# A graph network's second convolution: ScalarE makes the parts of its packs, the last node tile comes in halves, the last scatter is short

### What is the reference?

```python
def _mean_aggr(h, src, dst, num_nodes):
    msgs = h[src]
    summed = jax.ops.segment_sum(msgs, dst, num_segments=num_nodes)
    deg = jax.ops.segment_sum(jnp.ones((src.shape[0],), h.dtype), dst, num_segments=num_nodes)
    return summed / jnp.maximum(deg, 1.0)[:, None]

def _sage_conv(h, src, dst, Wl, bl, Wr, num_nodes):
    agg = _mean_aggr(h, src, dst, num_nodes)
    return agg @ Wl.T + bl + h @ Wr.T

x = _layernorm(x + _L0_gnn_ref(x, src, dst, ...))             # softmax over edges
x = _layernorm(x + _L1_gnn_ref(x, edge_index, edge_attr, ...)) # messages over edges
h = jax.nn.relu(_sage_conv(x, src, dst, Wl1, bl1, Wr1, n))     # first convolution
h = _sage_conv(h, src, dst, Wl2, bl2, Wr2, n)                  # second convolution
x = _layernorm(x + h)
h = jax.nn.elu(_sage_conv(x, src, dst, W1l, b1, W1r, n))       # third
h = _sage_conv(h, src, dst, W2l, b2, W2r, n)                   # fourth
x = _layernorm(x + h)
```

### What was edited?

There are three. The last late scatter hands over the rows that hold edges (32 of 128: 100000 edges are 781 full columns and 32 rows). The first convolution's last node tile is loaded with two transfers, of 24 and of 25 blocks, and TensorE waits for the second ahead of block 24. In the packs of the second convolution ScalarE makes the three bf16 parts and VectorE the two differences between them; the steps of neighbouring packs are interleaved, the first difference has two buffers, and z is kept ahead of the differences and not after the third part. Two semaphores are merged into others on the way (`zeros_made`, `joint_cells_made`).

```diff
@@ -204,7 +204,7 @@
                 return tensor[0:parts, used[0] - width:used[0]]
             return part
 
-        HALF_GROUPS = NG // 2
+        HALF_GROUPS, HALF_BLOCKS = NG // 2, NT // 2
         ring = parts_of(area)
         src_rows = ring(P, RING * CH * F).rearrange("p (s c f) -> p s c f", s=RING, c=CH)
         sum_ring = ring(F, RING * TE)
@@ -331,6 +331,7 @@
         packed = late
         pack_rest1, pack_rest2 = [packed(P, PACK * F).rearrange("p (k f) -> p k f", f=F) for _ in range(2)]
         pack_out = packed(P, 2 * PACK * F).rearrange("p (b k f) -> p b k f", b=2, f=F)
+        pack_left1 = [pack_rest1, weigh[:, 0:2 * PACK * F].bitcast(f32).rearrange("p (k f) -> p k f", f=F)]
         turned_pack = hidden[0:F + 1, NT * F:NT * F + 2 * PACK * P].rearrange("p (b n) -> p b n", b=2)
 
         ps = ctx.enter_context(nc.psum_tensor("ps", [P, 8, 512], f32))
@@ -405,17 +406,19 @@
                         MESSAGE: " nh_made nh_kept nh_squared"}[kind])
                 for p, kind in enumerate(PASSES)]
 
-        cells_in_landed, cells_made, joint_cells_made = sem("cells_in_landed"), sem("cells_made"), sem("joint_cells_made")
+        cells_in_landed, cells_made = sem("cells_in_landed"), sem("cells_made")
         keys_turned, keys_kept, keys_stored = sem("keys_turned"), sem("keys_kept"), sem("keys_stored")
         keys_landed = [sem(f"keys_landed{h}") for h in range(RING // 2)]
-        zeros_made, adj_cleared, marked, redirected, joint_ones_made = (
-            sem("zeros_made"), sem("adj_cleared"), sem("marked"), sem("redirected"), sem("joint_ones_made"))
+        adj_cleared, marked, redirected, joint_ones_made = (
+            sem("adj_cleared"), sem("marked"), sem("redirected"), sem("joint_ones_made"))
         adj_made = [sem(f"adj_made{s}") for s in range(RING)]
         constants_kept = sem("constants_kept")
         late_redirected = sem("late_redirected")
         late_made, adj_ready = [sem(f"late_made{b}") for b in range(2)], sem("adj_ready")
         joint_landed, links_landed, linked = sem("joint_landed"), sem("links_landed"), sem("linked")
         held = sem("held")
+        last_half_landed = sem("last_half_landed")
+        part_cast, part_left = sem("part_cast"), sem("part_left")
         elsewhere_made = sem("elsewhere_made")
         slot_landed = [sem(f"slot_landed{s}") for s in range(SLOTS)]
         out_landed = [sem(f"out_landed{b}") for b in range(2)]
@@ -435,6 +438,18 @@
         def two_packs_back(base, g):
 
             return base + max(g - 1, 0) * PACK
+
+        def first_cast(g):
+            return 2 * g + 1
+
+        def second_cast(g):
+            return 2 * g + 2
+
+        def first_left(g):
+            return max(2 * g, 1)
+
+        def second_left(g):
+            return min(2 * g + 3, 2 * PACKS)
 
         def pack_tiles(g):
             return range(g * PACK, min((g + 1) * PACK, NT))
@@ -653,7 +668,7 @@
                               .then_inc(window_landed[s + c // CH], 16)
 
                 if kind == SOFT:
-                    sp.wait_ge(zeros_made, 1)
+                    sp.wait_ge(consts_made, 3)
                 for h in range(RING // 2):
                     load(0, h)
                 if kind == SOFT:
@@ -700,8 +715,12 @@
                 batches = nc.values_load(tile_ready[0:1, bass.ds(j, 1)], engines=[mybir.EngineType.SP], min_val=1,
                                          max_val=BATCHES + 1)
                 sp.wait_ge(adj_ready, batches)
-                sp.dma_start(slots[:, lane, 0:NT, :].rearrange("p b n -> p (b n)"),
-                             adj[bass.ds(j, 1), :, 0:NT * P].rearrange("a p c -> (a p) c")).then_inc(slot_landed[lane], 16)
+                to = HALF_BLOCKS if isinstance(j, int) and j == NT - 1 else NT
+                sp.dma_start(slots[:, lane, 0:to, :].rearrange("p b n -> p (b n)"),
+                             adj[bass.ds(j, 1), :, 0:to * P].rearrange("a p c -> (a p) c")).then_inc(slot_landed[lane], 16)
+                if to < NT:
+                    sp.dma_start(slots[:, lane, to:NT, :].rearrange("p b n -> p (b n)"), adj[j, :, to * P:NT * P])\
+                      .then_inc(last_half_landed, 16)
 
             def fill_joint(i):
                 sp.wait_ge(adj_ready, ROWS_DONE[i])
@@ -771,7 +790,7 @@
                                     pattern=[[-1, P]], channel_multiplier=1)
             nc.gpsimd.memset(tri_bf[0:1, :], 0.0).then_inc(consts_made, 1)
 
-            nc.gpsimd.memset(zeros, 0.0).then_inc(zeros_made, 1)
+            nc.gpsimd.memset(zeros, 0.0)
             nc.gpsimd.memset(one_h[:, :], 1.0)
             nc.gpsimd.memset(weigh[:, early_cols], float(REPEAT))
             chain.do(nc.gpsimd.memset(weigh[:, CH * P - P:], 1.0))
@@ -844,7 +863,7 @@
                     for t in range(ET - 3, ET - 1):
                         scatter(t)
                     scatter(ET - 1)
-                    pool.wait_ge(joint_cells_made, 1)
+                    pool.wait_ge(cells_made, 2)
                     for i in range(EXT):
                         pool.indirect_dma_start(
                             out=adj_all, out_offset=bass.IndirectOffsetOnAxis(ap=joint_cell[:, i:i + 1], axis=0),
@@ -885,9 +904,10 @@
                     pool.sem_inc(adj_ready, 1)
                     for i in range(BATCHES):
                         for c in range(i * BATCH, min((i + 1) * BATCH, SCATTERS - EARLY)):
+                            rows = min(P, n_edges - (EARLY + c) * P)
                             pool.indirect_dma_start(
-                                out=adj_all, out_offset=bass.IndirectOffsetOnAxis(ap=cell_late[:, c:c + 1], axis=0),
-                                in_=copies_late[:, c:c + 1], in_offset=None).then_inc(late_made[i % 2], 16)
+                                out=adj_all, out_offset=bass.IndirectOffsetOnAxis(ap=cell_late[0:rows, c:c + 1], axis=0),
+                                in_=copies_late[0:rows, c:c + 1], in_offset=None).then_inc(late_made[i % 2], 16)
                         if i:
                             batch_done(i - 1)
                     batch_done(BATCHES - 1)
@@ -1121,7 +1141,10 @@
 
                 pe.wait_ge(conv["evicted"], pack_end(q * NT, g))
 
-                wait(pe, conv["split"], two_packs_back(q * NT, g))
+                if q == 0:
+                    wait(pe, conv["split"], two_packs_back(q * NT, g))
+                elif g >= 2:
+                    pe.wait_ge(part_left, first_left(g - 2))
                 wait(pe, conv["zkept"], two_packs_back(q * NT, g))
                 for k in pack_tiles(g):
                     at = k % PACK * P
@@ -1153,6 +1176,8 @@
                 for s in range(NT):
                     if isinstance(j, int) and j == 0:
                         wait_for_packs(0, s)
+                    if isinstance(j, int) and j == NT - 1 and s == HALF_BLOCKS:
+                        pe.wait_ge(last_half_landed, 16)
                     last = nc.tensor.matmul(bank(lane % 2, P, PARTS_F), slots[:, lane, s, :],
                                             y[:, s, :, :].rearrange("p c f -> p (c f)"), start=s == 0, stop=s == NT - 1)
                 last.then_inc(conv["summed_up"], 1)
@@ -1437,20 +1462,45 @@
                                      ACT.Relu if q == 1 else ACT.Copy).then_inc(conv["evicted"], n)
 
             def keep_z_pack(q, g):
-                act.wait_ge(conv["split"], pack_end(q * NT, g))
+                if q == 0:
+                    act.wait_ge(conv["split"], pack_end(0, g))
                 n = len(pack_tiles(g))
                 nc.scalar.activation(z_sb[:, g * PACK:g * PACK + n, :], projected_pack(g % 2)[:, 0:n, F:2 * F], ACT.Copy)\
                   .then_inc(conv["zkept"], n)
 
-            def evict_and_keep_packs(q):
-                for g in range(PACKS):
-                    evict_pack(q, g)
-                    if g:
-                        keep_z_pack(q, g - 1)
-                keep_z_pack(q, PACKS - 1)
-
-            evict_and_keep_packs(0)
-            evict_and_keep_packs(1)
+            for g in range(PACKS):
+                evict_pack(0, g)
+                if g:
+                    keep_z_pack(0, g - 1)
+            keep_z_pack(0, PACKS - 1)
+
+            def y_part(g, c):
+                return parts_of_y[1][:, g * PACK:g * PACK + len(pack_tiles(g)), c, :]
+
+            def cast_first(g):
+                act.wait_ge(conv["projected"], pack_end(NT, g))
+                n = len(pack_tiles(g))
+                nc.scalar.activation(y_part(g, 0), projected_pack(g % 2)[:, 0:n, 0:F], ACT.Copy).then_inc(part_cast, 1)
+
+            def cast_second(g):
+                act.wait_ge(part_left, first_left(g))
+                nc.scalar.activation(y_part(g, 1), pack_left1[g % 2][:, 0:len(pack_tiles(g)), :], ACT.Copy).then_inc(part_cast, 1)
+
+            def cast_third(g):
+                act.wait_ge(part_left, second_left(g))
+                n = len(pack_tiles(g))
```

(40 more changed lines are left out.)

### Where does the old version spend its time?

One profiled execution on the slowest core, in us unless ns is written; L12 is line 12 of the kernel. 1 busy time (PEld: TensorE's weight loads), 2 busy tenths in 40 slices (PEclk: granted clock), 3 DMA queues, 4 the chain that ended last, 5 costly groups with the idle time before them and its releaser, 6 DMA issues.

```text
span 4365.4 us, 61634 instructions
## 1 busy us (share of the span) xinstructions
PE 3171.0 (73%) x18737; PEld 2359.7 (54%) x18737; DVE 2661.7 (61%) x5865; ACT 1559.5 (36%) x3684; POOL 2484.8 (57%) x2580
## 2 busy tenths in 40 slices
PE   0666666666666766676676766395677999999999
PEld 0444444444645444554454544374456777888777
DVE  5999999999776666666666665810004444333333
ACT  1888888887233333333333333200001111011000
POOL 7777777777777777777777777777770000000000
PEclk9999999999677677767777776697789999999999
DMA  7666666666255444554444543273444666766776
GB/s 255 227 229 230 233 227 224 230 234 206 79 150 136 131 131 132 132 135 135 132 130 132 131 131 85 71 250 118 134 161 168 249 246 242 257 247 236 289 271 220
DMA packets 389335, 802.66 MB, mean 184 GB/s; under 512 B 207610, under 2 KB 264798, under 8 KB 362862
## 3 DMA queue, kind: packets, MB, share of 16 engines
q1 hardware_dynamic: 241064, 591.07, 40.4%
q0 software_dynamic: 82320, 90.28, 9.4%
q10 hardware_dynamic: 65718, 118.62, 7.2%
HBM read 581.03 MB, written 218.64 MB: 183 GB/s over the span
## 4 chain that ended last, share of the span: by engine, by line
POOL 47%; PE 24%; issue 18%; DVE 7%; DMA 4%; ACT 0%; DVEq 0%; POOLq 0%
POOL area L806 26%; PE ps L1226 21%; POOL adj L888 8%; POOL adj L817 8%; DMA area<-relu_table,early 2%; POOL area L861 2%; DVE second L1758 1%; POOL dst_table L903 1%; DVE area L1774 1%; DVE second L1713 1%; PE ps L1109 1%; PE ps L957 1%; DVE second L1768 1%; POOL out_ring L791 1%; POOL area L791 1%
## 5 line engine op out<-in xcount | busy, mean ns | idle before, releaser
L806 POOL DMA_INDIRECT area<-src_table,early x784 | 749.7, 956 | 239.0 <-issue 239.0
L806 POOL DMA_INDIRECT area<-relu_table,early x784 | 739.7, 943 | 239.0 <-issue 226.2
L973 PE MATMUL ps<-ident,area 128*96 128x128 f32 x1568 | 456.3, 388 | 460.3 <-DMA area<-src_table,early 458.8
L973 PEld LDWEIGHTS ps<-ident,area 128*96 128x96 f32 x1568 | 324.8, 244 | 651.6 <-DMA area<-src_table,early 647.0
L1226 PE MATMUL ps<-second,area 128*128 128x288 bf16 x5194 | 650.7, 287 | 0.2 <-DVE second L1878 0.2
L1226 PEld LDWEIGHTS ps<-second,area 128*128 128x128 f16 x5194 | 508.0, 98 | 127.8 <-DVE second L1878 0.5
L1713 DVE SCALAR_TENSOR_TENSOR second<-second,area,ps 128x512 bf16<-128x512 f32 x784 | 537.4, 738 | 0.0
L985 PE MATMUL ps<-ident,area 96*128 96x96 f32 x2352 | 421.8, 346 | 143.5 <-ACT out_ring L1295 138.3
L985 PEld LDWEIGHTS ps<-ident,area 96*128 96x128 f32 x2352 | 356.7, 209 | 236.2 <-DVE area L1774 218.4
L1745 DVE TENSOR_TENSOR_SCAN area<-flags,area,ps 96x512 f32<-96x512 int8 x196 | 250.0, 1275 | 355.1 <-ACT dump L1281 351.8
L888 POOL DMA_INDIRECT adj<-out_ring x390 | 386.2, 990 | 126.6 <-issue 125.4
(11 more groups left out here) (332 smaller groups left out, 4948.5 us busy)
## 6 DMA issues: line engine op xcount, KB each, us to landing
area<-adj SPq DMA_DIRECT2D x147, 1632.0 KB, 6.6
area<-adj SPq DMA_DIRECT2D x55, 1568.0 KB, 7.0
adj<-early SPq DMA_DIRECT2D x102, 816.0 KB
soft_sums<-out_ring ACTq DMA_DIRECT2D x196, 384.0 KB
second<-key_dram SPq DMA_DIRECT2D x98, 512.0 KB, 4.1
area<-dst_table SPq DMA_DIRECT2D x784, 48.0 KB
sums<-out_ring ACTq DMA_DIRECT2D x196, 192.0 KB
second<-caps_dram SPq DMA_DIRECT2D x98, 192.0 KB, 4.1
```

Source lines behind the costliest of these rows:

```text
L806: pool.indirect_dma_start(out=src_rows[:, s, c, :], out_offset=None, in_=gather_table[p], in_offset=bass.IndirectOffsetOnAxis(ap=src_cols[ ...
L973: nc.tensor.matmul(ps[0:F, s % 2, at], src_rows[:, s, c, :], ident[:, :], start=False, stop=False)
```

### How fast was the old version?

| | |
|---|---|
| time, median of 3 runs | 4366.79 us (4364.97 to 4367.05) |
| profiled execution, its own time | 4367.19 us |
| its span in the profile | 4365.4 us |
| busy: TensorE, VectorE, ScalarE, GpSimd | 3171.0, 2661.7, 1559.5, 2484.8 us |
| last late scatter issued | at 3271.18 us |
| last node tile's load, last joint tile's, the links' issued | at 3284.03, 3284.41, 3284.88 us |
| last joint tile's 49 matmuls | 3299.44 us, for 6.17 us |
| first link matmul | 3307.57 us, 1.96 us idle before it, released by VectorE's split (L1878) |
| stretch of the packs | 3307.6 to 3356.5 us |
| VectorE, mean of one 128x384 operation: L1934, L1936, L1891, L1892, L1893, L1894, L1895 | 558, 559, 552, 557, 359, 559, 360 ns |
| first matmul of the second convolution's sums | at 3356.52 us |

### Did it help?

About level: a run takes 0.44% less time than it did.

The kernel after takes 4346.81 us (median of 6 runs, 4343.01 to 4349.17); the kernel before, on the same chip, 4366.41 us (4364.97 to 4367.14). The ratio is 0.9956, with a 95% interval of 0.9945 to 0.9966: 19.6 us less, where 7.3 us were forecast. The profiled execution of after took 4349.17 us, its span is 4347.4 us.

What follows compares the result with a forecast made beforehand. All three stretches were taken to lie on the chain of waits ahead of TensorE's nearly unbroken sums, VectorE bounding the packs at 3.77 us; 1 + 1.6 + 4.5 = 7.1 us, 4359.6 us; predicted 4359.5, range 4354.5 to 4363.5.

Steps and rivals of the forecast that it cites:

- the last scatter's term: Last scatter's issue to the node tile's load, 12.79 us: writing 32 rows for 128 gives 1 us (0 to 4).
- the packs: Second convolution's packs: three VectorE operations go to ScalarE, new loop 3.25 us, 0.5 us less per step, 4.5 us in all.
- the halves: First convolution's last node tile: matmuls under the load would give some 4 us, but only about 1.6 us comes out.
- a way below 4358 us: Time goes below 4358 us if the short scatter gives several us or the pack loop runs at TensorE's 3.0 us.
- the joint tile: Same-size load queued behind the last node tile; lands some 13.5 us after first issue, TensorE came at 15.4 us.
- ScalarE's part of the loop: In a pack's loop: first cast about 0.49, keeping z 0.49, eviction 0.59 us; with projection 1.53 and hand-overs, 3.25 us.
- a loop at that pace: Pack loop at TensorE's own 3.0 us, not 3.25 us; would bring the time below 4358 us.

### Why was the prediction wrong: the last scatter's term was 1 us and measured 12?

The kernel got 19.6 us faster (ratio 0.9956); 7.3 us were forecast, and the time lies below the range. The direction of every term was right. Two sizes were wrong, those of the scatter and of the packs, and the third, that of the halves, came out close by luck in the kernel with the halves alone. The three terms sum to 7.1 us; the 7.3 us are the time forecast, 4359.5 us, against the 4366.79 us known then.

**The main cause is the short last scatter, 12.0 us of the 19.6.** The prediction saw the 12.8 us between the last scatter and the next load in the chain of waits, said that no row shows how much of it goes by the number of rows written, and took 1 us, 0 to 4. That step failed, though a short scatter worth several us was named as a way below 4358 us. With the short scatter alone the kernel took 4355.23 us against 4367.25 us, and the loads that wait for the scatter went out 2.55 us behind it and not 13.23. The cause is not the number of rows: with all 128 rows written, and only the outside cells of repeated edges set 784 bytes apart, the kernel took 4355.19 us. What cost the time was that 95 of the 96 rows without an edge were repeats of one cell, and the kernel sends repeats to neighbouring two-byte cells.

In the trace the scatter's queue has its last packets within 2 us of the last issue in both kernels (51 packets between 3272 and 3273 us, none from there until the loads go out), but the loads waiting for it went out at about 3284 us before and 3274 us after. The packets do not tell the two scatters apart: the queue has 82320 of them in both kernels, though the changed one writes 96 rows less, so that when each row was written cannot be read from them. The Trainium skill, page "DMA: Bandwidth & Descriptors", section "Specifications", says that transfers below 512 B are done as read-modify-write. The same page, section "Anatomy of one DMA — SWDGE (gpsimd) path", says that the semaphore update waits until the last byte is confirmed in the target memory; the trace agrees in that the packets are over some 11 us before the loads of the kernel before go out. That read-modify-writes of one short piece of memory queue behind one another would fit both sentences, but no run shows it: with the outside cells 8 bytes apart, a quarter as many in each piece, a quarter of the delay was expected to stay, 2.5 us, and 1.2 us stayed. The mechanism is open; that the neighbouring cells are the cause is shown.

**What the chain hid.** About 10 us are the wait itself (9.85 us in the trace of the changed kernel, 10.7 us with the short scatter alone). Some 2.5 us more came behind it. Before, TensorE stood idle for 12.5 us, through the rest of the scatter's wait and the whole of the last node tile's load, and was then granted a clock of 0.50 for 3.1 us, so that this tile's sums took 7.7 us. With the short scatter alone the load runs under the sums of the tile before, TensorE has no pause, and the last tile's sums take 6.0 us at a clock of 1.00: 1.7 of the 2.5 us are the clock, 0.7 us the load. A wait that shrinks moves the next transfer under other work and takes away the idle time behind which the clock had been low; the prediction added its terms as if they were independent.

**The halves.** Forecast 1.6 us; alone they gave 0.8 us in the medians, not to be told from nothing (ratio 0.9987 to 1.0007), and 1.5 us in the trace. That the number agrees is luck. The prediction had TensorE wait for the joint tile, a tile of the same size queued behind the halves, and put its landing 13.5 us after the first load's issue; it landed after 11.6 us, 2.4 us before TensorE came to it, and ended no wait. What kept the gain small is that half the tile took 5.9 us to land where the whole took 7.8 us, and that the matmuls, started sooner, ran 4.0 us at a granted clock of 0.50 and not 3.1. Together with the short scatter even that is gone: without the halves the changed kernel took 4347.09 us, ratio 0.9951 against 0.9956, since the links' load, 15.6 to 15.9 us long, ends the wait in both. The links' load is issued when the sums of the tile before the last are through, so landing the last tile sooner does not move it. The prediction did not see that one part of the change would take the other's gain.

**The packs.** Forecast 3.25 us a pack and 4.5 us in all, where it had been 3.77; measured 3.01 us a pack and 7.4 us in the trace (48.95 to 41.54 us). With the packs alone the kernel took 5.6 us less, 4361.65 us, its packs 8.5 us less. The mechanism was right: VectorE at 3.5 us of work a pack set the pace and no longer does. The mis-sized term is ScalarE's part of the loop that goes from a pack's projection over ScalarE to the next projection. The prediction added the busy times of cast, z and eviction, 0.49 + 0.49 + 0.59 = 1.57 us. The timeline has them start at 3317.06, 3317.45 and 3317.82 us, so that from the cast's start to the eviction's end it is 1.35 us: the second and the third each start some 0.1 us before the one ahead ends. The Trainium skill, page "ScalarE: Activation LUTs", section "What ACT_TABLE_LOAD costs", says that back-to-back activations overlap by about 93 ns; the trace agrees, with starts 0.39 and 0.37 us apart at 0.49 us of busy time. The hand-overs come to 0.06 us where the prediction had allowed 0.15. So the loop over ScalarE takes 1.58 + 1.36 + 0.06 = 3.0 us, no more than TensorE's own work of a pack (turn 0.44, link 1.02, project 1.55), and a loop at that pace the prediction had named as a way below 4358 us.

**Against the gain** stood TensorE's clock in the profiled execution, 1.6 us of it in one stretch: the first 177 matmuls of the second convolution's sums took 23.27 us at a granted clock of 0.93, where they had taken 21.69 us at 1.00. With the packs alone they took 21.68 us, with the halves alone 23.81 us; it differs between the traces of these kernels and was not followed further. Another dip lies ahead of it: behind the 3.67 us of waiting for the links the clock was 0.50 from 3295.9 to 3299.0 us, and the first 48 link matmuls took 3.81 us, where they took 2.20 us at 1.00 with the packs alone.

The three parts alone sum to 12.0 + 5.6 + 0.8 = 18.4 us, the whole gives 19.6; the difference is within what the intervals leave open (each reaches 4 to 5 us to either side).

### What carries over to other kernels?

Padding rows in a scatter are not free because their data goes nowhere: see where their writes land, and either leave them out or set dump cells far apart (cells 8 bytes apart gave the 12 us here, within the noise). When a completion comes long after its last packet, ask where the writes land before asking how many there are. And when a change shortens a wait at the head of a queue of loads, draw up the queue anew: here the end of a 12.8 us wait took a second part's gain with it, and gave 1.7 us of TensorE's clock besides. Adding busy times of back-to-back ScalarE instructions sized a loop 0.2 us too long per pack.

### What was not expected of the hardware?

Ninety-five two-byte writes to neighbouring cells of DRAM delay the completion of their scatter by about 10 us, an estimated 0.1 us for each on average (13.23 us to the second load's issue, against 3.14 us with the same 128 rows written 784 bytes apart and 4.36 us with the cells 8 bytes apart), while the packets in the trace look the same. In two other traces with the neighbouring cells the second load went out 14.64 and 14.85 us behind the scatter. A scatter of 128 two-byte rows to scattered cells completes as fast as one of 32 rows (3.14 against 2.55 and 3.38 us).
